# Both first linear layers in one-pass products of split operands, with lift times degree as a three-row product

## The edit

An operand is split in two: the part that the one-pass type holds (`up`), and what is left of it (`low`). Each product of a 128-row slice becomes three one-pass products (up x up, low weight x up, up weight x low) that add up in the same bank. The upper part of the turned sum is written by ACT where it copied before; the lower part is a new pass of DVE over each turned tile. The weights are split once at the start of each call. The products run two groups behind the transposes in place of one, and statistics three groups behind the sum in place of two.

`lift` and the degree become one-pass operands of three rows (upper, lower and upper `lift` against upper, upper and lower degree), and one more product per output half adds them in the bank. The DVE pass for it and the broadcast transfer are gone. Each group loads 3 x 512 degrees, a transfer that ACT issues after the first four groups. In `first_norm_phase` the three rows of both are made. Statistics go to a buffer of four groups, which one copy moves to the table.

```diff
...
-        degT = sp.sb("degT", [TQ, T, P])
-        ps = sp.ps("ps", [P, KC])
+        degT = [sp.sb(f"degT_{n}", [TQ, T, P], ONE_PASS) for n in ("up", "low")]
+        rank = [sp.sb(f"rank_{n}", [3, D], ONE_PASS) for n in ("up", "low")]
+        pick = sp.sb("pick", [P, 2])
+        ps = sp.ps("ps", [3, D])
...
-                sync.wait_ge(s_degT, 1)
-                sync.dma_start(deg_dram.rearrange("(t q p) -> q t p", q=TQ, p=P), degT[:, :, :]).then_inc(s_st, 16)
-                sync.wait_ge(s_st, 16)
+                sync.wait_ge(s_degT, 2)
+                for row, part in enumerate((0, 0, 1)):
+                    sync.dma_start(deg_dram[row, :].rearrange("(t q p) -> q t p", q=TQ, p=P), degT[part][:, :, :].bitcast(F32)).then_inc(s_st, 16)
+                sync.wait_ge(s_st, 48)
...
-                link(dve.tensor_copy(lift[:, :], ps[:, :]))
+                link(dve.tensor_copy(rank[0][:, :], ps[:, :]))
+                link(split_lower(dve, rank[1][:, :], ps[:, :], rank[0][:, :]))
+                link(dve.tensor_scalar(pick[:, 0:1], C.col[:, 0:1], 1.0, None, ALU.is_equal))
+                link(dve.tensor_scalar(pick[:, 1:2], pick[:, 0:1], -1.0, 1.0, ALU.mult, ALU.add))
+                link(dve.tensor_scalar(rank[0][:, :], rank[0][:, :].bitcast(F32), pick[0:3, 1:2], None, ALU.mult))
+                link(dve.scalar_tensor_tensor(out=lift[:, :], in0=rank[1][:, :].bitcast(F32), scalar=pick[0:3, 0:1],
+                                              in1=rank[0][:, :].bitcast(F32), op0=ALU.mult, op1=ALU.add))
                 dve.wait_ge(s_turn, T)
-                dve.tensor_copy(degT[:, :, :], turned[0:TQ, :, :]).then_inc(s_degT, 1)
+                dve.tensor_copy(degT[0][:, :, :], turned[0:TQ, :, :]).then_inc(s_degT, 1)
+                dve.wait_ge(s_degT, 1)
+                split_lower(dve, degT[1][:, :, :], turned[0:TQ, :, :], degT[0][:, :, :]).then_inc(s_degT, 1)
...
-                for o in range(KC):
-                    for k in range(KC):
-                        ins = pe.matmul(ps[:, o:o + 1], w[:, k, o * P:(o + 1) * P], coef[:, 1, k:k + 1],
-                                        start=k == 0, stop=k == KC - 1)
+                for k in range(KC):
+                    ins = pe.matmul(ps[:, :], coef[:, 1, k:k + 1].to_broadcast([P, 3]), w[:, k, :], start=k == 0, stop=k == KC - 1)
...
-        deg = [sp.sb(f"deg{s}", [P, ROWS]) for s in range(4)]
-        sumT = [sp.sb(f"sumT{s}", [P, KC, ROWS]) for s in range(2)]
-        lin = [sp.sb(f"lin{s}", [P, KC, ROWS]) for s in range(2)]
+        deg = [sp.sb(f"deg{s}", [3, ROWS], ONE_PASS) for s in range(4)]
+        up, low = ([sp.sb(f"{n}{s}", [P, KC, ROWS], ONE_PASS) for s in range(4)] for n in ("up", "low"))
+        w_parts = [sp.sb(f"w_{n}", [P, KC, D], ONE_PASS) for n in ("up", "low")]
...
-        stats_now = [sp.sb(f"stats_now{s}", [P, KC, 6]) for s in range(2)]
+        stats_now = sp.sb("stats_now", [P, KC, 4, 6])
+        by_four = NG // 4 * 4
...
-                    if lift is not None:
-                        if not at.below(4):
-                            wait_alone(sync, s_done, KC * (g - 3), s_held)
-                        sync.dma_start(deg[s][:, :], deg_dram[bass.ds(g * ROWS, ROWS)].rearrange("(a n) -> a n", a=1)
-                                       .to_broadcast([P, ROWS])).then_inc(s_deg[s], 16)
+                    if lift is not None and at.below(4):
+                        sync.dma_start(deg[s][:, :].bitcast(F32), deg_dram[:, bass.ds(g * ROWS, ROWS)]).then_inc(s_deg[s], 16)
...
-                    pe.wait_ge(s_turned, KC * g + KC)
+                    pe.wait_ge(s_low, KC * g + KC)
                     if not at.below(2):
                         pe.wait_ge(s_lin, KC * (g - 1))
+                    if lift is not None:
+                        pe.wait_ge(s_deg[at.slot(4)], 16 * (at.use(4) + 1))
+                    held = at.slot(4)
                     for o in range(KC):
+                        if lift is not None:
+                            pe.matmul(prod[s][o][:, :], lift[:, o * P:(o + 1) * P], deg[at.slot(4)][:, :], start=True, stop=False)
                         for k in range(KC):
-                            ins = pe.matmul(prod[s][o][:, :], w[:, k, o * P:(o + 1) * P], sumT[s][:, k, :],
-                                            start=k == 0, stop=k == KC - 1)
+                            ins = split_products(pe, prod[s][o][:, :], [p[:, k, o * P:(o + 1) * P] for p in w_parts],
+                                                 (up[held][:, k, :], low[held][:, k, :]), k == 0 and lift is None, k == KC - 1)
                         ins.then_inc(s_prod, 1)
+
+                pe.wait_ge(s_wlow, 1)
 
                 def step(at):
                     pe.wait_ge(s_sum, 2 * at.g + 2)
                     if not at.below(2):
-                        pe.wait_ge(s_turned, KC * (at.g - 1))
+                        pe.wait_ge(s_low, KC * (at.g - 1))
                     for c in range(KC):
                         turn_rows(pe, C, sum4[at.slot(4)], c, turn[at.slot(2)][c], s_turn)
-                    if not at.below(1):
-                        products(at.shift(-1))
+                    if not at.below(2):
+                        products(at.shift(-2))
                 over_all(pe, NG, step)
+                products(end.shift(-1))
...
-                def linear(at):
+                def linear(at, loads):
                     g, s = at.g, at.slot(2)
-                    target = y[at.slot(4)] if lift is None else lin[s]
-                    if lift is None and not at.below(4):
+                    if not at.below(4):
                         act.wait_ge(s_y[at.slot(4)], 16 * at.use(4))
                         act.wait_ge(s_mean, KC * (g - 3))
-                    if lift is not None and not at.below(2):
-                        act.wait_ge(s_done, KC * (g - 1))
                     for o in range(KC):
                         act.wait_ge(s_prod, KC * g + o + 1)
-                        ins = act.activation(target[:, o, :], prod[s][o][:, :], ACT.Identity, bias=par[:, 2, o:o + 1])
+                        ins = act.activation(y[at.slot(4)][:, o, :], prod[s][o][:, :], ACT.Identity, bias=par[:, 2, o:o + 1])
                         ins.then_inc(s_lin, 1)
+                    if loads and lift is not None:
+                        act.dma_start(deg[at.slot(4)][:, :].bitcast(F32), deg_dram[:, bass.ds((g + 4) * ROWS, ROWS)]).then_inc(s_deg[at.slot(4)], 16)
...
-                    if not at.below(2):
-                        act.wait_ge(s_prod, KC * (g - 1))
+                    g = at.g
+                    if not at.below(4):
+                        act.wait_ge(s_prod, KC * (g - 4 + 1))
                     for c in range(KC):
                         act.wait_ge(s_turn, KC * g + c + 1)
+                        target, source = up[at.slot(4)][:, c, :], turn[at.slot(2)][c][:, :]
                         if scale is None:
-                            act.copy(sumT[s][:, c, :], turn[s][c][:, :]).then_inc(s_turned, 1)
+                            act.copy(target, source).then_inc(s_up, 1)
                         else:
-                            act.activation(sumT[s][:, c, :], turn[s][c][:, :], ACT.Copy, scale=scale[:, 0, c:c + 1]).then_inc(s_turned, 1)
-                    if not at.below(1):
-                        linear(at.shift(-1))
+                            act.activation(target, source, ACT.Copy, scale=scale[:, 0, c:c + 1]).then_inc(s_up, 1)
...
+                    if not at.below(2):
+                        linear(at.shift(-2), not at.ends(NG, 2))
...
-                    if lift is not None:
-                        dve.wait_ge(s_deg[s], 16 * (at.use(4) + 1))
-                        if not at.below(4):
-                            dve.wait_ge(s_y[s], 16 * at.use(4))
+                    if at.last(NG):
                         for o in range(KC):
                             dve.wait_ge(s_lin, KC * g + o + 1)
-                            dve.scalar_tensor_tensor(out=y[s][:, o, :], in0=deg[s][:, :], scalar=lift[:, o:o + 1],
-                                                     in1=lin[at.slot(2)][:, o, :], op0=ALU.mult, op1=ALU.add).then_inc(s_done, 1)
-                    if at.last(NG):
-                        for o in range(KC):
-                            dve.wait_ge(done, KC * g + o + 1)
                             for k in range(T):
                                 dve.bn_stats(stats[:, o, g + k, :], y[s][:, o, k * P:k * P + dm.TP]).then_inc(s_mean, 1)
                         dve.wait_ge(s_mean, KC * g + KC * T)
                         return
+                    alone = isinstance(g, int) and g >= by_four
+                    if s == 0 and not alone and not at.below(4):
+                        dve.wait_ge(s_mv, at.i)
                     for o in range(KC):
-                        dve.wait_ge(done, KC * g + o + 1)
```

(74 more changed lines are left out.)

## The program it belongs to

```python
def _gin_conv(x, src, dst, n, W1, b1, gamma, beta, W2, b2):
    agg = jax.ops.segment_sum(x[src], dst, num_segments=n)
    h = x + agg
    h = jax.nn.relu(_batchnorm(h @ W1 + b1, gamma, beta))
    return jax.nn.relu(h @ W2 + b2)
h = _batchnorm(x, g0, b0)
h = _gin_conv(h, src, dst, n, W1a, b1a, g1, bt1, W1b, b1b)
h = jax.nn.relu(h)
h = _gin_conv(h, src, dst, n, W2a, b2a, g2, bt2, W2b, b2b)
...
x = x + relu(h)
```

## Where the time went without the edit

| What | Before |
|---|---|
| Median of three, lowest to highest | 5610.51 us, 5608.29 to 5615.41 us |
| The profiled execution: its time, its span | 5615.59 us, 5613.8 us |
| PE, PEld busy | 91%, 70% |
| DVE busy | 75% |
| ACT, POOL busy | 51%, 38% |
| First call, products from first to last start | 3694.4 to 4151.1 us |
| Second call, products from first to last start | 4788.4 to 5210.0 us |

### Its profile

One profiled execution on the slowest core, in us unless ns is written; L12 is line 12 of the kernel. 1 busy time (PEld: TensorE's weight loads), 2 busy tenths in 40 slices (PEclk: granted clock), 3 DMA queues, 4 the chain that ended last, 5 costly groups with the idle time before them and its releaser, 6 DMA issues. The chain is left out here.

```text
span 5613.8 us, 95309 instructions
## 1 busy us (share of the span) xinstructions
PE 5085.9 (91%) x25668; PEld 3924.1 (70%) x25668; DVE 4195.0 (75%) x11752; ACT 2852.0 (51%) x4672; POOL 2148.4 (38%) x2211
## 2 busy tenths in 40 slices
PE   6897888599799999999999988879979987999899
PEld 3456777488688888888888877734449976555677
DVE  7988989588677777777777774368879943666566
ACT  5773444244355555555555543435548743455343
POOL 2332333265244444444444436644420075544000
PEclk9998999799899999999999999989999999999999
DMA  7990000166444444444444428879979987998799
GB/s 300 398 400 3 2 3 2 51 212 214 161 139 139 141 139 140 140 139 141 138 142 138 143 98 267 290 272 341 329 257 343 315 296 261 310 306 293 316 419 389
DMA packets 446597, 1197.13 MB, mean 213 GB/s; under 512 B 75814, under 2 KB 131516, under 8 KB 446426
## 3 DMA queue, kind: packets, MB, share of 16 engines
q1 hardware_dynamic: 241984, 596.74, 31.6%
q10 hardware_dynamic: 112666, 410.19, 18.5%
q0 software_dynamic: 91776, 188.25, 10.9%
HBM read 674.21 MB, written 566.42 MB: 221 GB/s over the span
## 5 line engine op out<-in xcount | busy, mean ns | idle before, releaser
L1971 POOL DMA_INDIRECT gi_a<-raw,all_dst_last x392 | 411.2, 1049 | 449.7 <-DVE gi_sum L2082 380.6
L1563 POOL DMA_INDIRECT gru_c<-context,all_src_last x392 | 472.4, 1205 | 117.0 <-issue 105.8
L1691 ACT ACTIVATE gru_new<-gru_pre,gru_bias 128x512 f32<-128x512 f32 x196 | 142.0, 724 | 731.7 <-DVE gru_pre L1761 731.7
L1572 POOL TENSOR_TENSOR gru_rstd<-gru_rstd,all_minus_half 128x4 f32<-128x4 f32 x98 | 102.3, 1044 | 870.4 <-DVE gru_shift L1797 870.4
L2161 ACT ACTIVATE go_aT<-go_yt,all_coef 128x512 f32<-128x512 f32 x392 | 296.4, 803 | 269.4 <-DMA go_yt<-yT 236.2
L647 DVE TENSOR_SCALAR sg_same<-sg_keyrow,sg_ids 128x128 f32<-128x128 f32 x784 | 211.6, 343 | 276.2 <-PE sg_keyrow L600 276.2
L615 PE MATMUL sg_total<-sg_msg,sg_same 128*128 128x256 f32 x1568 | 370.2, 390 | 51.2 <-DMA sg_msg<-z,all_dst_otherT 21.1
L2197 PE MATMUL go_prod<-all_w2b,go_aT 128*128 128x256 f32 x1568 | 364.7, 387 | 32.7 <-ACT go_aT L2161 28.9
L664 ACT COPY sg_out<-sg_total 128x512 f32<-128x512 f32 x392 | 229.5, 585 | 306.9 <-PE sg_total L615 306.9
L615 PEld LDWEIGHTS sg_total<-sg_msg,sg_same 128*128 128x128 f32 x1568 | 294.8, 193 | 105.2 <-issue 52.1
L2197 PEld LDWEIGHTS go_prod<-all_w2b,go_aT 128*128 128x128 f32 x1568 | 292.4, 191 | 105.4 <-ACT go_aT L2161 56.8
(11 more groups left out here) (393 smaller groups left out, 15166.6 us busy)
## 6 DMA issues: line engine op xcount, KB each, us to landing
raw<-sg_out SPq DMA_DIRECT2D x98, 1024.0 KB
yT<-gi_y ACTq DMA_DIRECT2D x196, 512.0 KB
go_yt<-yT SPq DMA_DIRECT2D x196, 512.0 KB
hT<-nrm_hT ACTq DMA_DIRECT2D x98, 512.0 KB
gru_hT<-hT SPq DMA_DIRECT2D x98, 512.0 KB
nrm_x<-in_x SPq DMA_DIRECT2D x97, 512.0 KB
h<-nrm_h ACTq DMA_DIRECT2D x97, 512.0 KB
gru_x<-in_x SPq DMA_DIRECT2D x97, 512.0 KB
```

The lines of the kernel that those rows point to most:

```text
L1563: pool.indirect_dma_start(c4[g % 4][:, k, :], None, ctx_dram, bass.IndirectOffsetOnAxis(ap=edges.last[:, n:n + 1], axis=0)).then_inc(s_c[g ...
L1971: pool.indirect_dma_start(a4[at.slot(4)][:, 2 * j:2 * j + 2, :].rearrange("p k c -> p (k c)"), None, raw, bass.IndirectOffsetOnAxis(ap=edg ...
```

## Expected

DVE was taken to bound both calls after the change, at 4.50 us a group in the first and 4.33 in the second. 5610.5 - 20 (first call) + 4 (once) = 5595 us; predicted 5594 us, range 5555 to 5628 us.

## Timing with the edit

The kernel needs nearly the same time, 0.25% less.

The changed kernel takes 5594.59 us (median; 5589.09 to 5619.98) against 5611.48 us before, timed beside it: a ratio of 0.9975, 95% interval 0.9965 to 0.9984, 14 us less by the ratio and 17 us by the medians, with 9 to 20 us inside the interval. The two calls of `gin_in_phase` moved in opposite directions. The time of a group is read from the first to the last start of the ACT pass that empties the turned banks, which is some 97 groups (the columns are minimum, median and maximum ns, then first and last start in us).

What follows compares the result with a forecast made beforehand.

Steps and rivals of the forecast that it cites:

- The limit in the second call: Second call of `gin_in_phase`: DVE would set the time after the change, 4.33 us a group, with no gain.
- the term of 4.33 us for DVE's group: Second call: sum 1.42 us, statistics 1.28, two lower passes of 0.686 and about 0.25 of waits make 4.33 us.
- the named limit: First call: DVE, not PE, would set the time after the change, at 4.50 us a group.
- The price for DVE in that call: First call: lift pass lost, lower part gained, about equal; some 0.25 us won on statistics copy and waits, giving 4.50 us.
- the forecast of 20 us for the first call: First call: 4.50 us a group in place of 4.70, 98 x 0.20 = 20 us less.
- the strongest way to a slower kernel: DVE in a longer ring of waits: second call 4.6 us a group, first 4.65, kernel 5637 us; slower had chance 0.13.
- the transfer spared in the first call: First call: a broadcast of 256 KB is spared in a stage whose DMA share is 0.93; no separate time given.
- The fixed cost: Splitting the weights twice and making the three degree rows would cost some 4 us once.

## Review

### Why the prediction's time was right and its two calls were wrong

The prediction gave 5594 us, and 5594.59 us were measured. But its sum was 20 us less in the first call, nothing in the second and 4 us once, while the traces show 22.8 us more, 45.8 us less and some 6 us once. Errors of 43 us in the one call and 46 us in the other cancelled. The total came out by luck and is no proof of the reasoning.

**The main cause of the measured gain is the second call, where two parts of the change work only together: one-pass products on PE, and statistics copied once in four groups on DVE.** They took 45.8 us off it, of which the first call lost 22.8 us again. Before, PE had no idle time in the second call at 4.30 us a group. The one-pass products freed PE, but with statistics copied after each group DVE ran at 4.29 us, and nothing was gained (416.4 us for the call against 417.5). With the rarer copy alone PE held it at 4.29 us (416.6 us). With both it takes 3.83 us a group and 371.7 us.

**The limit in the second call was named rightly, its size was not.** The prediction said that DVE would set the time after the change, and DVE is busy 197.25 of 200 us there. PE, busy 195.41 us, is close behind; that DVE sets the time is shown by the statistics copied after each group again, work for DVE alone, with which a group went from 3.83 to 4.29 us while PE's busy time fell to 177.20 us. DMA's share is 0.99, but the kernel with the lift product in 128 rows has the same 3.83 us at a share of 0.94, so DMA is not what sets it. The step that failed is the term of 4.33 us for DVE's group, which added durations (1.42, two of 0.686 and 1.28 us, together 4.07) and 0.25 us of waits, and was 0.5 us too large. Two things were wrong in it. Passes that do not wait for the pass ahead overlap: the six passes took 3.73 us from start to start, 0.34 us less than their durations were taken for. The Trainium skill, "VectorE: DVE Perf Modes", in "The DRAIN you can't avoid", has a next instruction that is not held start earlier than one that waits until the pipeline has emptied. The trace agrees: the next pass starts 0.08 us before the shown end of the pass ahead. And the waits were carried over from the kernel before although they belonged to the copy that the change makes rare. Of the 0.25 us only 0.10 was left (3.83 against 3.73). Copied after each group, a copy of 0.17 us kept DVE 0.47 us from its next pass, and the call at 4.29 us a group.

**In the first call the named limit was wrong.** The prediction priced each product of three rows as one pass, 0.225 us, put PE at about 4.25 us a group and let DVE set 4.50. Plain one-pass products did come at 0.23 us. But every change of row count, from 128 to three or back, costs PE about 0.2 us more, and a group has four of them. This is the step that failed here: the prediction put those changes at nothing. PE was busy for 200.00 of 200 us and a group took 4.91 us, while DVE had idle time. With the same product in 128 rows, 125 of them zero, a group took 4.10 us and the kernel 5517.15 us; with the two three-row products side by side, two changes in place of four, it took 4.45 us and 5560.17 us. The changes of row count alone turned what would be a gain of some 56 us in the first call (453.6 to 397.8 us) into a loss of 22.8 us. The trace shows where the time goes: the weight loads of the three-row product and of the plain one behind it start only with their products (3903.19 and 3903.61 us), while a plain load starts a step ahead. The Trainium skill, "TensorEngine Tiling (Array Packing)", in "Key Properties", says that changing the tiling mode drains TensorE. The steps agree with such a drain, 1.32 us for four across a three-row product against 0.93 us with 128 rows; that a three-row product counts as another mode is not shown by any run here.

The price for DVE in that call, 4.50 us a group, was too high as well. With the lift product left out DVE was the limit, busy 198.30 of 200 us, at 3.93 us a group. So even without the changes of row count the forecast of 20 us for the first call would have missed, then on the low side.

**What the prediction named as the strongest way to a slower kernel did not happen.** It was a longer ring of waits between DVE, ACT and PE that would slow both calls. In the second call the ring ran at 3.83 us a group with DVE nearly always busy, and in the first the slowness went away with 128 rows in the lift product, the ring unchanged.

**That the transfer spared in the first call brought anything is not shown.** The broadcast of 256 KB went and the DMA share fell from 0.93 to 0.82, but PE set the time. With the rarer copy alone and the broadcast still there, the first call ran at 4.49 us a group, faster than with the whole change. It may count once the three-row price is gone. As an estimate, share times group gives 0.93 x 4.70 = 4.4 us of DMA time a group before and 0.93 x 4.10 = 3.8 us with 128 rows and no broadcast; 4.4 would not fit in a group of 4.10 us. No run put the broadcast back there.

**The fixed cost** was some 6 us where 4 were forecast. The longer ends of the two calls are 3.5 and 1.5 us of it, the way into the first call, with the preparation of the three rows, 2.5 us, and the way into the second call took 1.5 us less.

### What to carry to other kernels

Price a product in a stream by the distance between starts, and keep the row count of neighbouring products the same where it is as far apart as three and 128: padding a three-row product with zero rows to 128 took 78.6 us off this kernel's first call at no cost in transfers. On DVE add start distances and not durations, and count a small copy that waits for the pass ahead of it by the hole that it makes (0.17 us of work, over 0.5 us of time). When a change takes work off one engine and puts work on another, as here off PE and onto DVE, look at once at what can be taken off the second; without it the second call gained 1 us in place of 46. And test the parts alone, as here a copy made four times rarer gave by itself as much as the whole change.

### What the runs showed of the hardware that was not expected

A change between 128 and three rows costs PE some 0.2 us on the average of both ways: 0.81 us a group for four changes (4.91 against 4.10 us), of which taking out two gave back 0.46 us (4.91 against 4.45) and the other two hold 0.35 us. At a change the weight load does not start ahead of its product, as it does between products of 128 rows. By the starts shown the way back is the dearer one: 0.09 us over the plain 0.23 on the way in, and 0.19 and 0.11 us over it on the two steps after. The small number of rows is not the cost by itself. With two three-row products side by side it is 0.66 us from the start of the pair to the next plain product (3903.24 to 3903.90), the way out included, where two plain steps are 0.46 us. Whether 32, 64 or 96 rows would cost the same was not tried.
